# Turning the attention probabilities in pairs, behind a later score pair

## The diff under test

Both additions of a pair of units now stand together in the even slot two after the pair's first unit, behind one reciprocal for both row sums. Both turns of a pair stand together in the slot four after its first unit, behind that slot's score pair and ahead of its jobs. The copies of ScalarE come one slot later. There are six probability buffers in place of four and four columns of exponent bias in place of two. The weighing stays in its slot. Many jobs and side jobs are moved by up to two slots.

```diff
--- before.py
+++ after.py
@@ -23,44 +23,45 @@
 
 
 LAYER0_JOBS = [
-    (0, "query", 1), (0.5, "value", 0), (2.75, "value", 1), (3.25, "value", 2), (5.75, "value", 3),
-    (6.5, "key", 1), (8, "query", 2), (8.75, "key", 2), (19.25, "query", 3), (20.5, "key", 3)]
+    (0, "query", 1), (0.5, "value", 0), (2.25, "value", 1), (2.25, "value", 2), (4.25, "value", 3),
+    (6.5, "key", 1), (8.75, "query", 2), (10.75, "key", 2), (18.75, "query", 3), (20.5, "key", 3)]
 
 LAYER1_JOBS = [
     (6.5, "out_product", 0), (6.5, "out_product", 1), (10, "x1_transpose", 0), (10.25, "x1_transpose", 1),
-    (12.25, "hop0", 0), (12.25, "hop0", 1), (12.5, "hop0", 2), (14.75, "hop0", 3), (16, "source_score", 0),
-    (17.25, "hop12", 0), (18.5, "hop12", 1), (19, "hop12", 2), (21, "hop12", 3), (22.5, "diffuse2", 0),
-    (22.75, "diffuse2", 1), (24.5, "diffuse2", 2), (24.5, "diffuse2", 3), (26.5, "diffuse1", 0),
-    (28.25, "diffuse1", 1), (28.75, "diffuse1", 2), (28.75, "diffuse1", 3)]
+    (12.25, "hop0", 0), (12.5, "hop0", 1), (14.25, "hop0", 2), (14.75, "hop0", 3), (16, "source_score", 0),
+    (16.25, "hop12", 0), (18.5, "hop12", 1), (19, "hop12", 2), (21.25, "hop12", 3), (22.5, "diffuse2", 0),
+    (22.75, "diffuse2", 1), (24, "diffuse2", 2), (24.5, "diffuse2", 3), (26.5, "diffuse1", 0),
+    (28, "diffuse1", 1), (28.75, "diffuse1", 2), (28.75, "diffuse1", 3)]
 
 NEXT_JOBS = [
     (27.75, "query", 0), (30.5, "key", 0)]
 
 LAYER0_SIDE = [
-    (0, "edge_sum", 2), (2, "edge_exp", 2), (4, "edge_exp", 3), (4, "edge_mask", 2), (5, "edge_sum", 3),
-    (5, "edge_mask", 3), (16, "head_split", 0), (23, "head_split", 1), (30, "head_split", 2),
+    (0, "edge_sum", 2), (2, "edge_exp", 2), (4, "edge_mask", 2), (4, "edge_exp", 3), (6, "edge_sum", 3),
+    (6, "edge_mask", 3), (14, "head_split", 0), (23, "head_split", 1), (30, "head_split", 2),
     (31, "keep_value", 0)]
 NEXT_SIDE = [
-    (20, "x_split", 0), (24, "x_split", 1), (25, "edge_sum", 0), (25, "edge_sum", 1), (27, "edge_exp", 0),
+    (20, "x_split", 0), (22, "x_split", 1), (23, "edge_sum", 0), (27, "edge_sum", 1), (29, "edge_exp", 0),
     (30, "edge_exp", 1), (31, "edge_mask", 0), (31, "edge_mask", 1)]
 LAYER1_SIDE = [
-    (5, "head_split", 3), (7, "stats0", 0), (7, "stats0", 1), (8, "moments0", 0), (10, "normalize0", 0),
-    (16, "edge_score", 0), (16, "leaky", 0), (16, "edge_score", 1), (16, "edge_score", 2), (16, "alpha_exp", 0),
-    (16, "leaky", 1), (16, "alpha_exp", 1), (17, "edge_score", 3), (17, "leaky", 2), (17, "leaky", 3),
-    (18, "alpha_exp", 2), (19, "alpha_split", 0), (20, "alpha_split", 1), (20, "alpha_exp", 3),
+    (5, "head_split", 3), (8, "stats0", 0), (8, "stats0", 1), (8, "moments0", 0), (10, "normalize0", 0),
+    (16, "edge_score", 0), (16, "leaky", 0), (16, "edge_score", 1), (16, "alpha_exp", 0), (16, "leaky", 1),
+    (16, "alpha_exp", 1), (17, "edge_score", 2), (17, "leaky", 2), (18, "edge_score", 3), (18, "alpha_exp", 2),
+    (19, "leaky", 3), (19, "alpha_split", 0), (20, "alpha_split", 1), (20, "alpha_exp", 3),
     (20, "alpha_split", 2), (21, "alpha_split", 3), (25, "hop1_split", 0), (25, "hop1_split", 1),
-    (30, "moments1", 0), (31, "normalize1", 0)]
+    (31, "moments1", 0), (31, "normalize1", 0)]
 
 FIRST_JOBS = [
-    (2, "att_product", 0)]
+    (2.25, "att_product", 0)]
 FIRST_SIDE = [
-    (7, "setup_out", 0), (7, "setup_hop12", 0), (9, "setup_hop0", 0), (9, "setup_hop12", 1),
-    (13, "setup_hop0", 1), (16, "setup_out", 1), (17, "setup_out", 2), (22, "setup_out", 3)]
+    (6, "setup_hop0", 0), (7, "setup_hop12", 0), (9, "setup_hop12", 1), (10, "setup_out", 0),
+    (11, "setup_hop0", 1), (15, "setup_out", 1), (18, "setup_out", 2), (24, "setup_out", 3)]
 
 SPLITS = ("x_split", "query", "key", "x1_transpose", "hop12", "head_split", "hop1_split")
 SETUPS = ("setup_hop0", "setup_hop12", "setup_out")
 WEIGHTS_SLOT = 25
-NORM_LAG = 1
+TURN_LAG = 4
+WEIGH_LAG = 7
 RING = 3
 X_BIAS_SLOT = 14
 SLOTS = range(32)
@@ -154,8 +155,8 @@
     HT = HD // P
     UNITS = HEADS * NT
     HOPS = w_k.shape[0]
-    BUFS = 4
-    assert UNITS == len(SLOTS) and UNITS % BUFS == 0 and NT == 4 and KT == 2 and HT == 4 and HOPS == 3 and N == 512
+    BUFS = 6
+    assert UNITS == len(SLOTS) and NT == 4 and KT == 2 and HT == 4 and HOPS == 3 and N == 512
 
     ctx = ExitStack()
     with ctx:
@@ -191,7 +192,7 @@
         last_value = sb("last_value", [P, NT, 2 * DH])
         column_bias = sb("column_bias", [P, N], BF16)
         row_neg_scale = sb("row_neg_scale", [P, NT])
-        exp_bias = sb("exp_bias", [P, 2])
+        exp_bias = sb("exp_bias", [P, NT])
         row_sum = sb("row_sum", [P, NT])
         row_inv = sb("row_inv", [P, NT])
         probs = sb("probs", [P, BUFS, N])
@@ -265,6 +266,9 @@
         def row_tile(u):
             return u // 2 % NT
 
+        def unit_probs(s, u):
+            return probs[:, (s * UNITS + u) % BUFS, :]
+
         def parts(name, index):
             slot = index % 2
             rows2 = slice(2 * index, 2 * index + 2)
@@ -314,7 +318,7 @@
         scores_done = every("scores_done", UNITS)
         exp_bias_written = every("exp_bias_written", UNITS)
         exp_written = every("exp_written", UNITS)
-        inv_written = every("inv_written", UNITS)
+        inv_written = every("inv_written", UNITS // 2)
         probs_written = every("probs_written", UNITS)
         probs_turned = every("probs_turned", UNITS)
         turned_written = every("turned_written", UNITS)
@@ -591,7 +595,7 @@
                 probs_written.wait(pe, s, u + 1, back=back)
                 turned_written.wait(pe, s, u - 1, back=back)
                 for j in range(NT):
-                    last = nc.tensor.transpose(turned_bank[u % 2][:, tile(j)], probs[:, u % BUFS, tile(j)], ident[:, :])
+                    last = nc.tensor.transpose(turned_bank[u % 2][:, tile(j)], unit_probs(s - back, u)[:, tile(j)], ident[:, :])
                 last.then_inc(probs_turned.sem, 1)
 
             def weigh(s, plan, back, pair, half):
@@ -620,15 +624,17 @@
 
             def step(s, plan):
                 for slot in SLOTS:
-                    if plan.unit(slot, 7) and slot % NT == 2:
-                        back, u = plan.unit(slot, 7)
+                    if plan.unit(slot, WEIGH_LAG) and (slot - WEIGH_LAG) % NT == NT - 1:
+                        back, u = plan.unit(slot, WEIGH_LAG)
                         weigh(s, plan, back, u // (2 * NT), u // NT % 2)
                     if plan.layer0 and slot % 2 == 0:
                         score_pair(s, plan, slot)
+                    if slot % 2 == 0:
+                        for lag in (TURN_LAG, TURN_LAG - 1):
+                            if plan.unit(slot, lag):
+                                turn(s, *plan.unit(slot, lag))
                     for name, index in plan.slots[slot]:
                         job(plan, s, name, index)
-                    if plan.unit(slot, 2):
-                        turn(s, *plan.unit(slot, 2))
 
             step(-1, BEFORE)
             step(0, FIRST)
@@ -742,9 +748,9 @@
                                          ).then_inc(value_written.sem, 1)
 
             def exponent(s, back, u):
-                i, half = u % NT, probs[:, u % BUFS, :]
+                i, half = u % NT, unit_probs(s - back, u)
                 exp_bias_written.wait(act, s, u + 1, back=back)
-                nc.scalar.activation(half, half, ACT.Exp, bias=exp_bias[:, u % 2:u % 2 + 1],
+                nc.scalar.activation(half, half, ACT.Exp, bias=exp_bias[:, u % NT:u % NT + 1],
                                      scale=-1.0, accum_out=row_sum[:, i:i + 1]
                                      ).then_inc(exp_written.sem, 1)
 
@@ -764,8 +770,8 @@
                         exponent(s, *plan.unit(slot, 1))
                     for name, index in plan.taken[slot]:
                         job(plan, s, name, index)
-                    if plan.unit(slot, 3):
-                        take_turned(s, *plan.unit(slot, 3))
+                    if plan.unit(slot, TURN_LAG):
+                        take_turned(s, *plan.unit(slot, TURN_LAG))
                     for name, index in plan.side[slot]:
                         job(plan, s, name, index)
 
@@ -842,20 +848,24 @@
                 nc.vector.memset(wait_carrier[:, u % 2:u % 2 + 1], 0.0)
                 i = row_tile(u)
                 nc.vector.tensor_tensor_reduce(
-                    out=probs[:, u % BUFS, :], in0=score_bank[u % 2][:, :], in1=column_bias[:, :],
+                    out=unit_probs(s, u), in0=score_bank[u % 2][:, :], in1=column_bias[:, :],
                     scale=row_neg_scale[:, i:i + 1], scalar=HIGHEST, op0=ALU.add, op1=ALU.min,
-                    accum_out=exp_bias[:, u % 2:u % 2 + 1]).then_inc(exp_bias_written.sem, 1)
+                    accum_out=exp_bias[:, u % NT:u % NT + 1]).then_inc(exp_bias_written.sem, 1)
+
+            def invert_sums(s, back, u):
+
+                pair = slice(u % NT, u % NT + 2)
```

(16 more changed lines are left out.)

## The computation

```python
qkv = (x @ W_qkv).reshape(B, N, HEADS, 3, DIM_HEAD)
q, k, v = (jnp.transpose(qkv[..., i, :], (0, 2, 1, 3)) for i in range(3))
dots = jnp.einsum('bhid,bhjd->bhij', q, k) * scale
dots = jnp.where(m2, dots, -big)
attn = jax.nn.softmax(dots, axis=-1) * LA
adj = jnp.where(m2, adjacency_mat[:, None], 0.0)
dist = jnp.where(m2, distance_mat[:, None], big)
attn = attn + LG * adj + LD * jnp.exp(-dist)
out = jnp.einsum('bhij,bhjd->bhid', attn, v)
...
x = _layernorm(x + attention(x, adj))
x = _layernorm(x + graph_layer(x, adj))
```

## Baseline

| | before |
|---|---|
| time, median of 3 | 1646.32 us |
| profiled execution, its time | 1640.66 us |
| its span | 1638.9 us |
| TensorE matmul busy | 1513.6 us (92%) |
| TensorE weight load busy | 1131.6 us (69%) |
| VectorE busy | 1382.1 us (84%) |
| ScalarE busy | 1088.0 us (66%) |
| GpSimd busy | 365.4 us (22%) |
| mean granted TensorE clock | 0.976 of full |

### Its profile

The page is one execution under the profiler, slowest core; times in us unless marked ns, Lnnn a source line. Parts: engine busy times, 40 slices in busy tenths (PEclk is TensorE's granted clock), DMA queues, the critical chain, the costliest instruction groups (busy, mean ns, idle before and its releaser), DMA issues.

```text
span 1638.9 us, 29460 instructions
## 1 busy us (share of the span) xinstructions
PE 1513.6 (92%) x10060; PEld 1131.6 (69%) x10060; DVE 1382.1 (84%) x3931; ACT 1088.0 (66%) x2433; POOL 365.4 (22%) x326
## 2 busy tenths in 40 slices
PE   6889999999999999999999999999999999999966
PEld 4557777767776767777767777677777767777755
DVE  5878979798897988979798898988979798897944
ACT  4767667586666767667586666767667577666732
POOL 1012213141131312213141131313113141120302
PEclk9999999999999999999999999999999999999987
DMA  4101010110101102011110102011110110100100
GB/s 143 67 20 54 26 49 27 54 40 27 41 27 54 40 28 59 20 55 27 54 39 27 45 23 67 27 45 43 33 41 27 54 40 27 54 14 27 27 14 13
DMA packets 45156, 65.34 MB, mean 40 GB/s; under 512 B 3536, under 2 KB 23632, under 8 KB 45008
## 3 DMA queue, kind: packets, MB, share of 16 engines
q1 hardware_dynamic: 45008, 63.46, 12.8%
HBM read 55.06 MB, written 8.39 MB: 39 GB/s over the span
## 4 chain that ended last, share of the span: by engine, by line
DVE 37%; issue 34%; PE 24%; ACT 2%; POOL 1%; SPq 1%; DMA 0%; ACTq 0%; DVEq 0%; POOLq 0%
DVE probs L857 8%; PE job_bank L465 5%; PE job_bank L466 5%; PE job_bank L467 5%; PE out_bank L617 4%; DVE x_lo L875 3%; PE score_bank L584 3%; PE turned_bank L594 3%; DVE hop_lo L875 2%; DVE edge L914 2%; DVE row_inv L853 2%; DVE exp_bias L844 2%; DVE hop L943 2%; DVE k_lo L875 2%; DVE y L954 2%
## 5 line engine op out<-in xcount | busy, mean ns | idle before, releaser
L747 ACT ACTIVATE probs<-probs,exp_bias 128x512 f32<-128x512 f32 x512 | 369.8, 722 | 211.2 <-DVE exp_bias L844 211.1
L857 DVE SCALAR_TENSOR_TENSOR probs<-probs,row_inv,edge_row 128x512 f32<-128x512 f32 x512 | 453.2, 885 | 18.2
L844 DVE CUSTOM_DVE_ANT_0 probs<-score_bank,column_bias,row_neg_scale 128x512 f32<-128x512 f32 x512 | 381.7, 746 | 102.2 <-issue 74.1
L755 ACT ACTIVATE turned<-turned_bank 128x512 f32<-128x512 f32 x512 | 303.6, 593 | 181.8 <-PE turned_bank L594 181.8
L594 PE MATMUL turned_bank<-ident,probs 128*128 128x128 f32 x2048 | 297.9, 277 | 35.0 <-DVE probs L857 34.9
L594 PEld LDWEIGHTS turned_bank<-ident,probs 128*128 128x128 f32 x2048 | 236.0, 141 | 94.2 <-DVE probs L857 62.5
L1022 POOL TENSOR_TENSOR edge_row<-edge_row,adj_row 128x512 f32<-128x512 f32 x64 | 83.4, 1304 | 604.5 <-ACT edge_row L702 585.7
L617 PE MATMUL out_bank<-turned,value 128*64 128x256 f32 x1536 | 188.6, 388 | 0.0
L465 PE MATMUL job_bank<-hop_hi,edge_hi 128*128 128x256 f32 (+1 forms) x512 | 153.1, 299 | 18.5 <-DVE hop_lo L875 14.6
L584 PE MATMUL score_bank<-k_hi,q_hi 64*128 64x512 f32 x512 | 128.6, 498 | 35.5 <-DVE k_lo L875 29.8
L467 PE MATMUL job_bank<-hop_hi,edge_lo 128*128 128x256 f32 (+1 forms) x512 | 145.4, 284 | 0.0
(11 more groups left out here) (125 smaller groups left out, 3144.9 us busy)
## 6 DMA issues: line engine op xcount, KB each, us to landing
adj_row<-in_adj_dram SPq DMA_DIRECT2D x16, 1024.0 KB, 6.4
adj_t<-in_adj_t_dram SPq DMA_DIRECT2D x64, 256.0 KB, 2.7
x_turned<-in_x_t_dram SPq DMA_DIRECT2D x16, 512.0 KB, 4.4
mix<-in_x_dram SPq DMA_DIRECT2D x16, 512.0 KB, 4.0
out_dram<-y SPq DMA_DIRECT2D x16, 512.0 KB, 3.1
adj_t<-in_L_gnn_W_qkv_dram SPq DMA_DIRECT2D x2, 512.0 KB, 5.8
mask_in<-in_nodemask_dram SPq DMA_DIRECT2D x16, 64.0 KB, 3.4
edge<-in_L_gnn_W_qkv_dram SPq DMA_DIRECT2D x1, 512.0 KB, 8.2
```

The lines of the kernel that those rows point to most:

```text
L747: nc.scalar.activation(half, half, ACT.Exp, bias=exp_bias[:, u % 2:u % 2 + 1], scale=-1.0, accum_out=row_sum[:, i:i + 1]).then_inc(exp_wri ...
L755: nc.scalar.activation(turned[:, u % 2, :, i * P:(i + 1) * P], turned_bank[u % 2][:, :].rearrange("p (j i) -> p j i", j=NT), ACT.Copy).the ...
L844: nc.vector.tensor_tensor_reduce(out=probs[:, u % BUFS, :], in0=score_bank[u % 2][:, :], in1=column_bias[:, :], scale=row_neg_scale[:, i:i ...
L857: nc.vector.scalar_tensor_tensor(out=probs[:, u % BUFS, :], in0=probs[:, u % BUFS, :], scalar=row_inv[:, i:i + 1], in1=edge_row[:, tile, : ...
```

## Measured

The edit cost 4.0% of the run time.

The changed kernel takes 1710.25 us in the median of four runs (1707.4 to 1710.71), against 1644.92 us for the kernel before in the same comparison. The ratio is 1.0399, with a 95% interval of 1.0372 to 1.0426: slower by 4%.

A forecast was written before the change was run, and what follows sets the result against it. The prediction took TensorE to bound the kernel, busy 1513.6 of 1638.9 us. Its terms, 35 + 10 - 20 = 25 us, gave 1621 us, with a range of 1595 to 1650 us.

The forecast's parts named there:

- The turn's wait for its probabilities goes, and gives 35 us: On TensorE, turns stand two slots after the additions, so nearly all of 34.9 us over 77 waits should go.
- Turns standing together save little by themselves: On TensorE, a lone turn costs 0.42 us, one in a run of eight transposes about 0.48 us; nothing was counted.
- VectorE's waits for a turn should end with six buffers: On VectorE, a score unit comes two full slots after the turn freeing its buffer; no separate size given.
- 256 reciprocals less give 10 us: On VectorE, 256 of 512 reciprocals go, 0.17 us each, 44 us of busy time; 10 us counted on the path.
- The second score bank comes free later by one addition: On VectorE, both additions stand between a pair's score units and job results come in lumps; about 20 us taken back.
- The strongest way to the other side: Late second score unit and splits: 0.2 us new wait per pair, 51 us, about 1652 us; slower overall had chance 0.20.
- the gain of 45: The 35 us from the turn's wait on TensorE and 10 us from VectorE's reciprocals, before anything is taken back.

## Looking back

### Why the prediction was wrong

The prediction was 1621 us, a gain of 25; the measured time is 1710.25 us against 1644.92, a loss of 65. The main cause of the loss is the place of the two additions on VectorE, between the two score units of a pair, together with the changed job tables. With the turns moved one slot later in both kernels, moving both additions behind the second unit takes the time from 1718.2 to 1644.66 us. Putting one reciprocal and one addition per unit back into the changed kernel, as they stood before ("single additions" below), takes it from 1710.25 to 1647.9 us. With the job tables of before, the same two additions between the units cost nothing over single ones (1670.53 against 1674.24 us, both with paired turns). The loss shows in two ways. TensorE's score pair waits for VectorE to empty the second score bank, and TensorE's idle time grows from 125.3 to 180.9 us (152.4 us with single additions). And the granted clock is lower, 0.958 against 0.976, while in the kernel with single additions it is 0.980; what that costs is an estimate, up to the 37.7 us by which the matmul busy time of the changed kernel exceeds that with single additions.

Point by point:

- The turn's wait for its probabilities goes, and gives 35 us: the wait went as said, from 34.9 to 4.5 us, but the 35 us were not won. The kernel with the paired turns and the changed tables but single additions takes 1647.9 us, the same as before (ratio 1.001, 0.9993 to 1.0028). The score pair waits there instead: 55.7 us for the exponent bias, that is, for VectorE to have emptied the second score bank, and 31.4 us for the split of the key. The sum booked 35 us because one row of waits ends, and did not ask which wait would come last in its place.
- Turns standing together save little by themselves, and nothing was counted: no time was won, but TensorE's work did change. With single additions its matmul busy time fell by 23.5 us (1513.6 to 1490.1), of which the clock's estimate explains 6.4 us, and its idle time rose by 27.1 us (125.3 to 152.4). How much of this is the turns' and how much the tables' was not tried.
- VectorE's waits for a turn should end with six buffers: right. They were 26.6 us before, and the trace after has no such row. No gain was seen from it.
- 256 reciprocals less give 10 us: the reciprocals' busy time fell from 78.8 to 40.9 us and VectorE's as a whole by 24.7 us. The kernel with this saving, with both additions behind the pair and the turns one slot later, takes 1644.66 us, no less than before. So no gain is seen, but no run has this saving alone, and that kernel has a new wait of 45.4 us of the turns for ScalarE.
- The second score bank comes free later by one addition, and 20 us are taken back for it: this is the step that failed. The mechanism was named, but its price was half of the turn's wait and worked out from no row of VectorE. It measured 62 us (1710.25 against 1647.9 us with single additions), about three times as much, and 73.5 us in the pair of kernels that differ only in the place of the additions. One more addition takes 0.75 us in the median, but at 886.25 us of the timeline the two took 3.22 us together, with GpSimd at work, and a split of 1.75 us stood in the same gap. Of the 82.3 us by which the wait for the second bank grew, 52.1 us are there with single additions too.
- The strongest way to the other side was priced with a new wait of 0.2 us per pair, 51 us, less the gain of 45, which made 1652 us. By the trace the wait grew by 82.3 / 256 = 0.32 us per pair, and the gains set against it did not come. Neither the sum nor that sentence had a term for the clock. In the trace of the kernel before, the clock could be seen to fall behind such a wait. TensorE's timeline there, and a window in which the granted clock (the third number from the end) was 0.50:

```profile
887.56 0.50 PE L584 MATMUL score_bank<-k_hi,q_hi 64*128 64x512 f32 x2 [1.79 <-DVE k_lo L875]
...
889.16 0.63 PE L467 MATMUL job_bank<-x_hi,wqkv_lo 128*128 128x512 f32 x1
```

```profile
889.00:890.00 1.00, 1.00 (x3) 0.74 (x3) 1.00 (x3) 1.00 (x3) 0.00 (x0) 0.50 0.00 0
```

- The moved jobs had no term in the prediction. With turns and additions both in pairs, the changed tables take about 40 us more than those of before (1710.25 against 1670.53). With paired turns and single additions they take 26 us less (1647.9 against 1674.24). The score pair's wait for the second bank differs by 15.0 us between the former two (85.9 and 70.9 us); 27.4 of the 36.8 us between their spans are matmul busy time, at a clock of 0.958 and 0.969. Which moved job is to blame was not tried and stays open.

### What to carry to other kernels

When work of one engine is gathered into a lump, look at what that engine's in-order stream has on both sides of it: a lump between two units that another engine waits for as a pair delays the second by the lump and by all that stands beside it. Here the same lump behind the pair took 73.5 us less, but only once the work that waits for its results had been moved later too; with that work right behind the lump the time was 1757.93 us. Taking a wait away gains only if no other wait of the bounding engine comes last in its place; sum the idle time of that engine, not the row. And compare the busy time of the same matmuls as well: of the 66.2 us between the changed kernel and the one with single additions, only 28.5 us were idle time, and the other 37.7 us go with a lower granted clock.

### What the runs showed of the hardware

The same addition on VectorE (two inputs in SBUF, 128x512) took 0.75 us in the median and up to 1.83 us. It is long where GpSimd is at work: at 886.25 us two took 3.22 us, and GpSimd's own timeline has, for the same stretch,

```profile
885.94 1.30 POOL L1041 TENSOR_TENSOR edge_lo<-edge,edge_hi 128x512 fp32r<-128x512 f32 x1 [1.23 <-ACT edge_hi L727]
887.20 1.73 POOL L1047 TENSOR_TENSOR edge<-edge,adj_t 128x512 f32<-128x512 f32 x1
888.89 3.38 POOL L1041 TENSOR_TENSOR edge_lo<-edge,edge_hi 128x512 fp32r<-128x512 f32 x2
```

while two such additions elsewhere in the same kernel take 1.42 us (at 863.04 us of its timeline). The Trainium skill, in "SBUF — State Buffer", section "SBUF: two separate sides", has a VectorE instruction with two SBUF inputs and a GpSimd instruction that reads SBUF take turns at one pair of ports. The trace agrees with that: the two additions took 1.61 us each on average where the shortest takes 0.74 us, and the GpSimd instruction at 887.20 took 1.73 us where its shortest takes 1.27 us. The one at 885.94, which began before the additions, took 1.30 us, near its shortest of 1.27 us. So the lump was more than twice as long just where GpSimd was at work, and the wait of 2.07 us that recurs from graph to graph stood behind it.

The falls of the granted clock were also unexpected. One of them, to 0.68 over the 4 us from 858 us of the changed kernel's timeline, came behind gaps that were each under 1 us (0.76 and 0.83 us), and with the same gaps but for 0.08 us (0.68 and 0.83 us) the kernel with single additions kept the full clock at that place:

```profile
816.00:824.00 8.00, 6.08 (x41) 3.55 (x40) 6.97 (x27) 5.57 (x12) 1.22 (x2) 1.00 0.01 2
824.00:828.00 4.00, 4.00 (x28) 3.03 (x27) 2.70 (x5) 3.41 (x9) 0.32 (x1) 1.00 0.40 131
```

Within the changed kernel, the same wait of 2.07 us was followed by a fall in one graph and by none two graphs later (TensorE's timeline, then windows behind each wait, with a granted clock of 0.57 and 1.00):

```profile
685.68 0.50 PE L588 MATMUL score_bank<-k_hi,q_hi 64*128 64x512 f32 x2 [2.07 <-DVE exp_bias L850]
...
891.88 0.50 PE L588 MATMUL score_bank<-k_hi,q_hi 64*128 64x512 f32 x2 [2.07 <-DVE exp_bias L850]
```

```profile
686.00:690.00 4.00, 4.00 (x22) 3.60 (x19) 3.51 (x11) 3.27 (x10) 0.07 (x1) 0.57 0.00 0
...
892.00:896.00 4.00, 4.00 (x34) 3.60 (x35) 3.54 (x11) 3.75 (x10) 0.27 (x1) 1.00 0.00 0
```

So the clock is not read off one gap. Its mean was 0.958 in the changed kernel, 0.980 with single additions, and 0.974 with the additions behind the pair and the turns one slot later.
